# The last eight row tiles of adj in pieces, and the stores of out between their loads

### What is the reference?

```python
h = jnp.maximum(_layernorm(x, axis=-1), 0.0)      # eps 1e-5
Ax = adj @ h
outer = 0.01 * jnp.sum(h * Ax, axis=1, keepdims=True)
return x + (1.0 - 0.1 * h - outer)
```

### Which lines change?

The last eight row tiles, one block, are loaded in 1, 2, 2, 2, 3, 3, 6 and 9 pieces, with a semaphore for each piece, and DVE waits for each piece alone. The last tile is used in nine pieces, its last five one bank wide. SP stores blocks 0 to 6 of out, one ahead of each of the first seven of these tiles' loads, in its own queue; before, ACT stored each during the next block. The factor -R_CONST goes into the product at L233, and ACT adds the last tile's sums to out in two steps, the last one of them with a bias of one partial sum, before DVE adds that of the last bank.

```diff
@@ -50,11 +50,13 @@
     PU = UQ // PARTS
     TB = 2
 
-    LAST_LOADS = [(0, HC)] + [piece_columns(u) for u in range(NP // 2, NP - 1)]
-    LAST_LOADS += [(N - 2 * BANK, BANK), (N - BANK, BANK)]
-
-    LAST = [(*piece_columns(u), 0, u) for u in range(NP // 2)]
-    LAST += [(c, w, i, min(NP // 2 + i - 1, NP - 1)) for i, (c, w) in enumerate(LAST_LOADS) if i > 0]
+    PIECES = [piece_columns(u)[1] for u in range(NP)]
+    HALVES = [sum(PIECES[:3]), sum(PIECES[3:])]
+    THIRDS = [sum(PIECES[:2]), sum(PIECES[2:4]), sum(PIECES[4:])]
+    TAIL = [[N], HALVES, HALVES, HALVES, THIRDS, THIRDS, PIECES, PIECES[:4] + [BANK] * (sum(PIECES[4:]) // BANK)]
+    TAIL_LOADS = [[(sum(widths[:i]), w) for i, w in enumerate(widths)] for widths in TAIL]
+
+    LAST = [(c, w, next(u for u in range(NP) if c < sum(PIECES[:u + 1]))) for c, w in TAIL_LOADS[-1]]
 
     x_v = x.rearrange("(b p r) d -> p b (r d)", p=P, r=R)
     out_v = out.rearrange("(b p r) d -> p b (r d)", p=P, r=R)
@@ -97,7 +99,9 @@
 
         x_loaded = [sem(f"x_loaded{q}") for q in range(NQ)]
         adj_loaded = [sem(f"adj_loaded{s}") for s in range(SLOTS)]
-        last_loaded = [sem(f"last_loaded{i}") for i in range(len(LAST_LOADS))]
+
+        piece_loaded = [[sem(f"piece_loaded{k}_{j}") for j in range(max(len(TAIL[k]), len(TAIL[k + SLOTS])))]
+                        for k in range(SLOTS)]
         ident_zeroed = sem("ident_zeroed")
         ident_ready = sem("ident_ready")
         eps_ready = sem("eps_ready")
@@ -116,6 +120,7 @@
         gram_used = sem("gram_used")
         outer_ready = sem("outer_ready")
         out_ready = sem("out_ready")
+        last_begun = sem("last_begun")
         last_ready = sem("last_ready")
         stored = sem("stored")
 
@@ -145,13 +150,15 @@
                 for r in range(R):
                     slot_used(b, r, NP)
                     load(b, r)
-            for r in range(R - 1):
+            for r in range(R):
+                if r < NB - 1:
+
+                    sp.wait_ge(out_ready, (r + 1) * R)
+                    sp.dma_start(out_v[:, r, :], base[:, r, :]).then_inc(stored, 16)
                 slot_used(NB - 1, r, NP)
-                load(NB - 1, r)
-            slot_used(NB - 1, R - 1, NP)
-            for i, (c, w) in enumerate(LAST_LOADS):
-                sp.dma_start(adj_rows[:, SLOTS - 1, c:c + w],
-                             adj_v[NB - 1, R - 1, :, c:c + w]).then_inc(last_loaded[i], 16)
+                for j, (c, w) in enumerate(TAIL_LOADS[r]):
+                    sp.dma_start(adj_rows[:, r % SLOTS, c:c + w],
+                                 adj_v[NB - 1, r, :, c:c + w]).then_inc(piece_loaded[r % SLOTS][j], 16)
 
         @block.gpsimd
         def _(pool):
@@ -230,7 +237,7 @@
             def sum_columns(k, c, w, accum):
                 a = adj_rows[:, k, c:c + w]
                 products = gram[:, c % (BANKS * BANK):c % (BANKS * BANK) + w]
-                return nc.vector.scalar_tensor_tensor(out=a, in0=a, scalar=1.0, in1=products,
+                return nc.vector.scalar_tensor_tensor(out=a, in0=a, scalar=-R_CONST, in1=products,
                                                       op0=ALU.mult, op1=ALU.mult, accum_out=accum)
 
             def sum_row_tile(i, k):
@@ -242,16 +249,27 @@
             for k in range(SLOTS):
                 dve.wait_ge(adj_loaded[k], 16)
                 sum_row_tile(0, k)
-            with dve.Fori(1, NI - 1) as i:
+            with dve.Fori(1, NI - 2) as i:
                 for k in range(SLOTS):
 
                     dve.wait_ge(adj_loaded[k], i * 16 + 32)
                     sum_row_tile(i, k)
-            for k in range(SLOTS - 1):
-                dve.wait_ge(adj_loaded[k], NI * 16 + 16)
-                sum_row_tile(NI - 1, k)
-            for i, (c, w, load, u) in enumerate(LAST):
-                dve.wait_ge(last_loaded[load], 16)
+
+            def piece_landed(r, c):
+
+                for j, (first, _) in enumerate(TAIL_LOADS[r]):
+                    if first == c:
+                        uses = 1 if r < SLOTS or j >= len(TAIL[r - SLOTS]) else 2
+                        dve.wait_ge(piece_loaded[r % SLOTS][j], 16 * uses)
+
+            for r in range(R - 1):
+                for u in range(NP):
+                    c, w = piece_columns(u)
+                    piece_landed(r, c)
+                    dve.wait_ge(gram_ready, (NT - R + r) * NP + u + 1)
+                    sum_columns(r % SLOTS, c, w, partial[:, NT - R + r, u:u + 1]).then_inc(gram_used, 1)
+            for i, (c, w, u) in enumerate(LAST):
+                piece_landed(R - 1, c)
                 dve.wait_ge(gram_ready, (NT - 1) * NP + u + 1)
                 sum_columns(SLOTS - 1, c, w, last_partial[:, i:i + 1]).then_inc(gram_used, 1)
 
@@ -259,8 +277,7 @@
             dve.wait_ge(out_ready, NT)
             y = base[:, NB - 1, (R - 1) * D:R * D]
             last_sum = last_partial[:, len(LAST) - 1:len(LAST)].to_broadcast([P, D])
-            nc.vector.scalar_tensor_tensor(out=y, in0=last_sum, scalar=-R_CONST, in1=y,
-                                           op0=ALU.mult, op1=ALU.add).then_inc(last_ready, 1)
+            nc.vector.tensor_tensor(y, last_sum, y, ALU.add).then_inc(last_ready, 1)
 
         @block.tensor
         def _(pe):
@@ -377,7 +394,7 @@
 
             def finish(b, r):
                 act.wait_ge(gram_used, b * (R * NP) + (r + 1) * NP)
-                nc.scalar.activation(unread[:, 0:NP], partial[:, b * R + r, :], ACT.Copy, scale=-R_CONST,
+                nc.scalar.activation(unread[:, 0:NP], partial[:, b * R + r, :], ACT.Copy,
                                      accum_out=outer[:, r:r + 1]).then_inc(outer_ready, 1)
                 act.wait_ge(outer_ready, b * R + (r + 1))
                 y = base[:, b, r * D:(r + 1) * D]
@@ -406,21 +423,22 @@
                         finish(b - 1, r + R - 2)
                     else:
                         finish(b, r - 2)
-                    if r == 1:
-                        act.wait_ge(out_ready, b * R)
-                        store(b - 1, 0, R)
             act.wait_ge(out_ready, NT - 2)
             store(NB - 1, 0, R - 2)
             finish(NB - 1, R - 2)
             act.wait_ge(out_ready, NT - 1)
             store(NB - 1, R - 2, R - 1)
 
+            y = base[:, NB - 1, (R - 1) * D:R * D]
+            act.wait_ge(gram_used, (NT - 1) * NP + len(LAST) - 2)
+            nc.scalar.activation(unread[:, 0:len(LAST) - 2], last_partial[:, 0:len(LAST) - 2], ACT.Copy,
+                                 accum_out=outer[:, R - 1:R]).then_inc(outer_ready, 1)
+            act.wait_ge(outer_ready, NT)
+            nc.scalar.activation(y, y, ACT.Identity, bias=outer[:, R - 1:R]).then_inc(last_begun, 1)
+            act.wait_ge(last_begun, 1)
             act.wait_ge(gram_used, (NT - 1) * NP + len(LAST) - 1)
-            nc.scalar.activation(unread[:, 0:len(LAST) - 1], last_partial[:, 0:len(LAST) - 1], ACT.Copy,
-                                 scale=-R_CONST, accum_out=outer[:, R - 1:R]).then_inc(outer_ready, 1)
-            act.wait_ge(outer_ready, NT)
-            y = base[:, NB - 1, (R - 1) * D:R * D]
-            nc.scalar.activation(y, y, ACT.Identity, bias=outer[:, R - 1:R]).then_inc(out_ready, 1)
+            nc.scalar.activation(y, y, ACT.Identity,
+                                 bias=last_partial[:, len(LAST) - 2:len(LAST) - 1]).then_inc(out_ready, 1)
             act.wait_ge(last_ready, 1)
             store(NB - 1, R - 1, R)
             act.wait_ge(stored, 16 * (NB + 2))
```

### What did one profiled run look like?

How to read it: one execution, slowest core, us unless ns; L and a number is a source line. 1 busy time by engine, 2 the same in 40 slices (tenths; PEclk the granted TensorE clock), 3 DMA queues, 4 the chain that set the end, 5 groups by cost and what they waited for, 6 DMA issues and landing times.

```text
span 648.4 us, 7324 instructions
## 1 busy us (share of the span) xinstructions
PE 551.9 (85%) x2112; PEld 374.8 (58%) x2112; DVE 609.7 (94%) x820; ACT 141.6 (22%) x410; POOL 14.5 (2%) x14
## 2 busy tenths in 40 slices
PE   0699999999998988888988988988988888888886
PEld 0566666666665655655655655655655555555554
DVE  7999999999999999999998999989998999999998
ACT  3542221222212212212212212212212212212110
POOL 0070000000000000000000000000000000000000
PEclk9999999999999999999999999999999999999999
DMA  9999999999999999999999999999999999999991
GB/s 360 443 418 430 427 438 425 431 445 424 429 433 439 431 424 443 427 433 429 437 433 432 427 433 435 430 431 431 439 424 434 429 439 429 427 433 439 431 414 73
DMA packets 12901, 272.69 MB, mean 421 GB/s; under 512 B 1632, under 2 KB 1760, under 8 KB 4192
## 3 DMA queue, kind: packets, MB, share of 16 engines
q1 hardware_dynamic: 11456, 270.54, 97.2%
q10 hardware_dynamic: 1440, 2.10, 0.9%
HBM read 270.53 MB, written 2.10 MB: 420 GB/s over the span
## 4 chain that ended last, share of the span: by engine, by line
PE 74%; DVE 11%; issue 8%; DMA 5%; DVEq 1%; ACT 0%
PE gram L272 74%; DVE adj_rows L233 7%; DMA adj_rows<-adj 5%; DVEq L233 1%; DVE h L207 1%; DVE squares L194 1%; DVE total L188 1%; DVE hilo L217 1%; DMA base<-x 1%; DVE hilo L216 0%; DVE h L189 0%; ACT hT L346 0%; DVEq L238 0%; PE gram L284 0%; DVE rstd L202 0%
## 5 line engine op out<-in xcount | busy, mean ns | idle before, releaser
L233 DVE SCALAR_TENSOR_TENSOR adj_rows<-adj_rows,gram 128x1536 f32<-128x1536 f32 (+1 forms) x385 | 578.8, 1568 | 31.5 <-PE gram L272 20.0
L272 PE MATMUL gram<-hT,weights 128*128 128x512 f32 x2048 | 540.8, 406 | 69.2 <-DVE adj_rows L233 66.3
L272 PEld LDWEIGHTS gram<-hT,weights 128*128 128x128 f32 x2048 | 365.2, 188 | 243.8 <-DVE adj_rows L233 173.5
L350 ACT CAST weights<-hT 128x128 fp32r (+1 forms) x64 | 27.4, 428 | 355.7 <-PE gram L272 355.6
L380 ACT ACTIVATE unread<-partial 128x6 f32 (+1 forms) x63 | 13.1, 209 | 111.4 <-DVE adj_rows L233 111.4
L233 DVE DVE_READ_ACCUMULATOR adj_rows<-adj_rows,gram (+1 forms) x385 | 31.7, 82 | 0.0
L284 PE MATMUL gram<-ident,hilo 128*128 128x128 f32 x64 | 11.9, 350 | 21.9 <-DVE hilo L217 21.3
L351 ACT CAST weights<-hT 64x128 fp32r (+1 forms) x64 | 28.7, 448 | 0.7
L352 ACT CAST weights<-hT 64x128 fp32r (+1 forms) x64 | 28.6, 446 | 0.8
L384 ACT ACTIVATE base<-base,outer (+1 forms) x63 | 22.0, 349 | 7.2
L284 PEld LDWEIGHTS gram<-ident,hilo 128*128 128x128 f32 x64 | 9.6, 180 | 24.0 <-issue 17.6
(11 more groups left out here) (18 smaller groups left out, 7.7 us busy)
## 6 DMA issues: line engine op xcount, KB each, us to landing
adj_rows<-adj SPq DMA_DIRECT2D x59, 4096.0 KB, 29.4
adj_rows<-adj SPq DMA_DIRECT2D x9, 2048.0 KB, 15.4
base<-x SPq DMA_DIRECT2D x4, 512.0 KB, 5.4
out<-base ACTq DMA_DIRECT2D x7, 256.0 KB, 14.5
adj_rows<-adj SPq DMA_DIRECT2D x2, 768.0 KB, 27.3
adj_rows<-adj SPq DMA_DIRECT2D x2, 256.0 KB, 28.3
out<-base ACTq DMA_DIRECT2D x1, 192.0 KB, 6.5
out<-base ACTq DMA_DIRECT2D x2, 32.0 KB, 1.5
```

The lines of the kernel that those rows point to most:

```text
L233: return nc.vector.scalar_tensor_tensor(out=a, in0=a, scalar=1.0, in1=products, op0=ALU.mult, op1=ALU.mult, accum_out=accum)
L272: ins = nc.tensor.matmul(out_j, weights[:, k % 2, s, :], hT[:, c + j:c + j + BANK], start=(s == 0), stop=(s == 1))
L350: nc.scalar.copy(weights[:, r % 2, 0, :], rows[:, b, r, :])
```

### How fast was the old version?

| | before |
|---|---|
| time, median of 3 runs | 649.97 us (649.47 to 650.68) |
| the profiled execution's own time | 650.34 us |
| its span in the profile | 648.4 us |
| DVE busy | 609.7 us, 94% |
| PE busy | 551.9 us, 85% |
| moved by DMA | 272.69 MB, mean 421 GB/s |
| DVE at L233 waited for PE | 20.0 us, 31 times |
| DVE at L233 waited for loads of adj | 11.1 us, 13 times |

### What was expected?

DMA paces the middle; at the end VectorE's work bounds, transfers a near second. Stores 3.6 plus waits 3.9 give 7.5 us, less about 0.2, with about 0.1 given back: 7.2 to 7.5 off 649.97, forecast 642.6 us (640.8 to 645.6).

### Faster or slower?

| | before | after |
|---|---|---|
| time, median | 649.72 us (4 runs, 648.81 to 650.68) | 645.05 us (4 runs, 644.63 to 645.38) |
| span of the profiled execution | 648.4 us | 643.3 us |
| last product of DVE starts | 645.42 us | 640.49 us |
| last piece of adj lands | 638.4 us | 639.6 us |
| from 560 to 620 us DMA moved | 431 GB/s | 422 GB/s |

What follows compares the result with a forecast made beforehand.

Steps and rivals of the forecast that it cites:

- The six waits between tiles: VectorE's idle 0.65 us at each tile boundary up to tile 62 would go, six times, 3.9 us in all.
- The stores moved out of the earlier blocks: Six 256 KB stores, 0.6 us each, leave the time before tile 56, so it lands about 3.6 us earlier.
- the last landing "near 636.4": End of the loads: the last 256 KB piece lands about 28.3 us after 608.1, unchanged as no byte is saved.
- a near second bound: Transfers ending at 636.4, just ahead of the last product near 638.1, may cost some tenths at the sixths.
- VectorE's side of the sum: VectorE's last product starts near 638.1: 7.5 us gained, about 0.2 returned by the last tile's two extra products.
- The forecast of the slower side: Last block: 22 more transfers at 0.6 us each would put the last landing near 650, time about 654; slower: 0.03.
- The end: After the last products: ScalarE's steps at the end overlap them and give back about 0.1 us.
- the loads were nearly over at 635 us: Kernel before, its end: loads read as nearly over at 635 us, while the last product starts at 645.42.

### Why was the prediction right in its direction, and where its sum was off?

The prediction was 642.6 us, 7 us less than before, in a range of 640.8 to 645.6. Measured were 645.05 us, 4.7 us less: the direction held, the time lies near the upper end of the range, and a third of the forecast gain did not come.

**The main cause of the gain.** VectorE could begin a row tile (all but the very last) only when all of its 4 MB had landed, so it ran about a tile behind the loads, and 7.0 us passed from the last landing (638.4) to the last product (645.42). With the last tiles loaded in pieces it works on while a tile is still coming in, and only 0.9 us are left (639.6 to 640.49). Of the 6.1 us that this closes, 1.2 were lost again to a later last landing. The pieces alone, with the stores of out left where they were, took 644.59 us beside 649.07 for the kernel before and 644.96 for the full change: they are the whole gain.

**The six waits between tiles, held.** The prediction took 0.65 us each, 3.9 us in all. In the kernel before they add up to 4.2 us (0.95, 0.92, 0.65, 0.44, 0.63, 0.65). With the pieces and the stores left in place, none of note is left between the start of tile 56 and the last product.

**The stores moved out of the earlier blocks, 3.6 us: seen in part, and not kept.** Row tile 56, the first of the last eight, did start earlier, by 4.1 us in the profiles before and after (569.32 to 565.20). But with the pieces in and the stores left in place it started at 567.74, so some 1.6 us of the 4.1 are a difference between executions, and the stores gave 1.9 to 2.6 us. In the steady stage a block took 78.3 us with its store and 77.7 without, the 0.6 us that the prediction had taken for each. The prediction counted this into the end, because it held VectorE's work for the limit. It was not: in the last block the same stores take the same time of the full DMA engines. With the stores alone moved the kernel took 649.2 us for 649.07, and the interval of the ratio is 0.9996 to 1.0018. VectorE started tile 56 at 565.15 and waited 1.1 to 1.3 us ahead of each of the next six.

**The step that failed: the last landing "near 636.4", with the transfers only "a near second bound".** The prediction had the last piece of adj landed at 636.4 us, ahead of the last product at 638.1. The term was mis-sized twice. In the kernel before, the prediction added the 28.3 us to landing to 608.1 us, when the buffer came free; but SyncE issues the five pieces one after the other, 0.4 us each, and the last one left at 610.0 and landed at 638.4. Then it took the small pieces for free, from their time to landing of 28.3 us. That is about what a whole tile of 4 MB takes (29.4 us) in the same queue, so it is mostly the wait behind earlier loads and cannot show what a piece costs. They are not free: with the pieces in, 422 to 424 GB/s were moved from 560 to 620 us instead of 430 or 431, and the last piece landed at 639.6. So the loads ended 3.2 us later than forecast, and were the first bound and not the second: in the last three tiles VectorE lost 3.8 us to them. Strictly it was not the last piece that held it up, but the fourth of the last tile, which landed at 636.35; the six products from there on took 4.1 us. The miss adds up: VectorE's work alone would have brought the last product to 636.7 (565.20 and 71.5 us), 1.4 us before the forecast, and with 3.8 us lost it came at 640.49, 2.4 after it; 645.05 is 2.4 us more than 642.6.

**VectorE's side of the sum was sound, if 1.5 us too long.** Without the seven stores (their rows of out are not written then), the changed kernel has its loads in by 635.0 us, and VectorE goes from tile 56 (565.06) to its last product (636.55) in 71.5 us without a wait. The prediction had that product at 638.1. This kernel took 640.79 us, 8.3 us less than the kernel before: with the loads out of the way, VectorE's side allows more than the forecast gain.

**The forecast of the slower side**, 0.6 us for each extra transfer and 654 us, did not come about. What the 16 extra loads cost at the last landing is 0.8 to 2.4 us (637.2 and 638.4 with whole tiles, 639.2 to 639.6 with pieces), 0.05 to 0.15 us each, and the stores in the queue of the loads cost nothing visible beside their own bytes (430 GB/s with them, 431 before).

**The end.** From the start of the last product to the end of the span it was 3.0 us and is 2.8. The 0.21 us that VectorE waited for ScalarE ahead of its last addition are gone.

The Trainium skill, page "DMA: Bandwidth & Descriptors", section "Why a DMA increments its semaphore by 16 and not by 1", says that a transfer is shared by up to 16 engines that finish independently, and that the semaphore counts them all. The trace agrees as far as it shows: in the kernel after, a 768 KB piece landed at 636.35 (issued at 615.5, 20.8 us), when by the windows less than 0.3 MB of all loads was still to be moved, though five pieces of 256 KB, 1.3 MB, stood behind it. The slowest share decides when a piece counts as landed, and the GB/s at the end run ahead of it. The prediction read from 0.52 busy in ten microseconds that the loads were nearly over at 635 us; such a reading is the mean of the engines and not the landing that VectorE waits for.

### What carries over to other kernels?

When an engine runs a whole transfer behind a full DMA queue, cut the last transfers into pieces, as here coarse ones first and finer ones towards the end (other ways to cut them were not tried). The lag shrinks by as much per transfer as the engine is faster than the loads, here 9.0 us of work against 9.7 us a tile, so several transfers have to be cut: with the last tile alone in pieces the lag was still 7.0 us. Moving bytes from one stage with full DMA engines to a later one shifts waits, but not the end; look at what must have landed last before a gain upstream is counted. And work out the last landing from the issue of that very transfer, not from the moment its buffer came free.

### What did the runs show of the hardware that was not expected?

Smaller pieces cost DMA throughput even where the engines are full and the shortest rows are 2 KB to a partition: 422 to 424 GB/s from 560 to 620 us instead of 430 or 431, and a last landing 0.8 to 2.4 us later for the same bytes in 16 more loads. What in a transfer costs this (the shorter rows, or a fixed part of each transfer) was not told apart; the rate is already down at 423 to 426 GB/s from 560 to 600 us, where mostly halves of 16 KB rows are under way, beside 432 to 435 with whole tiles.

SyncE's issue of a load takes 0.33 to 0.44 us while there is room, and up to 5.8 us in the last block of the kernel after. The view of that line of the source, of the kernel after:

```profile
L160 SPq DMA_DIRECT2D adj_rows<-adj x28: 327/1006/5814, 535.1 to 625.0; - x28
...
DMA to landing us min/median/max: 14.6/26.0/31.8
```

These are the least, median and largest duration in ns, and the time from issue to landing. The time to landing falls to 14.6 us for the last one, where whole tiles had some 30: the late pieces spend at the issue what they no longer spend in the queue. It costs nothing that can be seen here, as the DMA engines stay full meanwhile (1.01 busy from 610 to 630 us). It looks as if a queue takes in only so many pieces ahead; how many, and of what, no run shows.
